# Four graph layers in one kernel: layer 1's node stage dealt out anew between ScalarE, VectorE and PSUM, and layer 3's output stored in chunks

## The edit

In layer 1's node stage the division by the degree goes from one VectorE instruction for a chunk to seven ScalarE instructions, placed after the move of the chunk's fifth tile; the squares of the means go to a PSUM bank in place of two SBUF buffers; that bank is taken from the products, which have three in place of four, and a product waits for the bank of three tiles before it (`y_read`, `m - 2` in place of `m - 3`). In the norm ScalarE takes five tiles of a block of fourteen and VectorE nine (eight and six before). In layer 3's node stage the gathers read the list of indices itself, through a ring of four chunks, without windows and loops; each chunk's output is stored when it is done, and the store of the whole at the end is dropped.

```diff
-        def fetch(pool, table, win, R, win_ready, fetched):
-            def one(j, q):
-                pool.wait_ge(win_ready, j * 2 + q + 1)
-                pool.sem_inc(pool_passed, 1)
-                for k in range(CH):
-                    pool.indirect_dma_start(R[:, q, k, :], None, table,
-                                            bass.IndirectOffsetOnAxis(win[:, q, k:k + 1], 0)).then_inc(fetched[q], 16)
-            chunks(pool, one)
-        def window(eng, win, index, j, q, win_ready):
-            eng.tensor_copy(win[:, q, :], index[:, bass.ds((j * 2 + q) * CH, CH)]).then_inc(win_ready, 1)
...
             spreads, normed_act = sem("pn_spreads"), sem("pn_normed_act")
-            y_bank = (2, 3, 6, 7)
+            y_bank, squares_of = (2, 3, 6), bank[7][:, 0:CH * F].rearrange("p (k f) -> p k f", f=F)
             WIDE = 2 * CH
             WIDES = NT // WIDE
-            BY_ACT = 8
+            BY_ACT = 5
             SHIFT_OF = CH * P
...
                 R = tmp("R", [P, RING, CH, 4 * F])
-                ms = tmp("ms", [P, 2, CH, F])
                 aT = tmp("aT", [P, 2, 2, P])
...
-                        def means(c):
-                            q = c % RING
-                            dve.wait_ge(fetched[q], (c // RING + 1) * (CH * 16))
-                            dve.tensor_tensor(R[:, q, :, 0:P], R[:, q, :, 0:P],
-                                              col["rdeg"][:, nodes(c)].unsqueeze(2).broadcast_to([P, CH, P]), ALU.mult
-                                              ).then_inc(mean_done, 1)
...
                             dve.wait_ge(ms_done, c + 1)
-                            dve.tensor_tensor(dev, dev, ms[:, c % 2, :, :], ALU.subtract).then_inc(var_done, 1)
+                            dve.tensor_tensor(dev, dev, squares_of, ALU.subtract).then_inc(var_done, 1)
                             dve.wait_ge(var_done, c * 2 + 1)
...
                                 wait(dve, y_read, m - 2)
-                                dve.scalar_tensor_tensor(accs[:, m % 3, :], bank[y_bank[m % 4]][:, F:2 * F],
+                                dve.scalar_tensor_tensor(accs[:, m % 3, :], bank[y_bank[m % 3]][:, F:2 * F],
                                                          col["amp"][:, m:m + 1], bias[:, :], ALU.mult, ALU.add
...
                                 dve.wait_ge(y_1, k + 1)
-                                dve.scalar_tensor_tensor(accs[:, k % 3, :], bank[y_bank[k % 4]][:, 2 * F:3 * F],
+                                dve.scalar_tensor_tensor(accs[:, k % 3, :], bank[y_bank[k % 3]][:, 2 * F:3 * F],
                                                          col["att"][:, k:k + 1], accs[:, k % 3, :], ALU.mult, ALU.add
...
                                 dve.wait_ge(y_2, k + 1)
-                                dve.scalar_tensor_tensor(Y[:, k, :], bank[y_bank[k % 4]][:, 0:F],
+                                dve.scalar_tensor_tensor(Y[:, k, :], bank[y_bank[k % 3]][:, 0:F],
                                                          col["has"][:, k:k + 1], accs[:, k % 3, :], ALU.mult, ALU.add
...
                         dve.wait_ge(signed, 1)
-                        means(0)
                         variance(0)
...
                             linear(m, 0, CH)
-                            if m == 3:
-                                means(1)
-                            elif m == 5:
+                            if m == 5:
                                 variance(1)
...
                             c = m // CH + 1
-                            if m % CH == 3 and c < NCH:
-                                means(c)
-                            elif m % CH == 5 and c < NCH:
+                            if m % CH == 5 and c < NCH:
                                 variance(c)
...
                             pe.wait_ge(aT_done, m + 1)
-                            wait(pe, y_read, m - 3)
+                            wait(pe, y_read, m - 2)
                             for h in range(2):
-                                mm = pe.matmul(bank[y_bank[m % 4]][:, 0:3 * F], aT[:, m % 2, h, :], W[:, h, :],
+                                mm = pe.matmul(bank[y_bank[m % 3]][:, 0:3 * F], aT[:, m % 2, h, :], W[:, h, :],
                                                start=h == 0, stop=h == 1)
...
                     def _(act):
+                        def means(c):
+                            q = c % RING
+                            act.wait_ge(fetched[q], (c // RING + 1) * (CH * 16))
+                            for k in range(CH):
+                                m = c * CH + k
+                                mean = act.activation(R[:, q, k, 0:P], R[:, q, k, 0:P], ACT.Copy,
+                                                      scale=col["rdeg"][:, m:m + 1])
+                            mean.then_inc(mean_done, 1)
...
                             act.wait_ge(mean_done, c + 1)
-                            wait(act, var_done, (c - 1) * 2)
-                            act.activation(ms[:, c % 2, :, :], R[:, c % RING, :, 0:F], ACT.Square).then_inc(ms_done, 1)
+                            wait(act, var_done, c * 2 - 1)
+                            act.activation(squares_of, R[:, c % RING, :, 0:F], ACT.Square).then_inc(ms_done, 1)
...
+                        means(0)
                         squares(0)
...
                                 y_squares(c - 1)
-                            if m % CH == 5 and c + 1 < NCH:
+                            if m % CH == 4 and c + 1 < NCH:
+                                means(c + 1)
                                 squares(c + 1)
...
-            wl, win_ready, fetched, u = sem("gn_wl"), sem("gn_win"), sems("gn_fetched", 2), sem("gn_u")
+            RING = 4
+            wl, fetched, u = sem("gn_wl"), node_rows, sem("gn_u")
             t_done, aT_done, h_done, hid_done, o_done, x_done, unit_row = (
                 sem("gn_t"), sem("gn_aT"), sem("gn_h"), sem("gn_hid"), sem("gn_o"), sem("gn_x"), sem("gn_unit"))
+            stored = sem("stored")
             sets = ((0, 4), (4, 3))
...
                     return st.enter_context(nc.sbuf_tensor(unique(name), shape, dt))
-                win = tmp("win", [P, 2, CH], I32)
-                R = tmp("R", [P, 2, CH, F])
+                R = tmp("R", [P, RING, CH, F])
                 U = tmp("U", [P, 2, CH, F])
...
                             sp.dma_start(t[:, :], d).then_inc(wl, 16)
+                        for c in range(NCH):
+                            nodes = slice(c * CH, c * CH + CH)
+                            sp.wait_ge(x_done, c * 2 + 2)
+                            sp.dma_start(out[:, nodes, :], X[:, nodes, :]).then_inc(stored, 16)
+                        sp.wait_ge(stored, NCH * 16)
...
                     def _(pool):
-                        fetch(pool, r3, win, R, win_ready, fetched)
+                        for c in range(NCH):
+                            wait(pool, u, (c - RING) * 2 + 1)
+                            for k in range(CH):
+                                m = c * CH + k
+                                pool.indirect_dma_start(R[:, c % RING, k, :], None, r3,
+                                                        bass.IndirectOffsetOnAxis(end_i[:, m:m + 1], 0)
+                                                        ).then_inc(fetched[c % RING], 16)
...
                     def _(dve):
-                        def inputs(j, q):
-                            c = j * 2 + q
-                            nodes = bass.ds(c * CH, CH)
-                            dve.wait_ge(fetched[q], j * (CH * 16) + CH * 16)
+                        def inputs(c):
+                            q, nodes = c % 2, slice(c * CH, c * CH + CH)
+                            earlier = 2 * len(range(c % RING, NCH, RING))
+                            dve.wait_ge(fetched[c % RING], (earlier + c // RING + 1) * (CH * 16))
                             wait(dve, t_done, c * 2 - 2)
-                            dve.tensor_tensor(U[:, q, :, :], R[:, q, :, :],
+                            dve.tensor_tensor(U[:, q, :, :], R[:, c % RING, :, :],
                                               col["has"][:, nodes].unsqueeze(2).broadcast_to([P, CH, F]), ALU.mult
                                               ).then_inc(u, 1)
-                            window(dve, win, end_i, j + 1, q, win_ready)
                             dve.wait_ge(u, c * 2 + 1)
...
-                        def outputs(j, q):
-                            c = j * 2 + q
+                        def outputs(c):
                             for h, (first, count) in enumerate(sets):
-                                a = bass.ds(c * CH + first, count)
+                                a = slice(c * CH + first, c * CH + first + count)
                                 dve.wait_ge(o_done, c * 2 + h + 1)
...
-                        for q in range(2):
-                            window(dve, win, end_i, 0, q, win_ready)
```

(20 more changed lines are left out.)

## The program it belongs to

```python
# layer 1: sums s, s2, max mx, min mn and degree deg over the edges of each node
mean = s / degc
var = jax.nn.relu(s2 / degc - mean * mean)
std = jnp.sqrt(var + EPS_STD)
agg = jnp.where(has, jnp.concatenate([mean, mx, mn, std], axis=1), 0.0)
amp = agg * (logD / AVG_D_LOG)
att = agg * jnp.where(has, AVG_D_LOG / jnp.maximum(logD, 1e-12), 0.0)
x = jnp.concatenate([agg, amp, att], axis=1) @ W + b
mu, v = jnp.mean(x, axis=0), jnp.var(x, axis=0)
x = h + jax.nn.relu(gamma * (x - mu) / jnp.sqrt(v + EPS_BN) + beta)
...
# layer 3, after the sum over the edges
h = (1.0 + eps) * x + aggregated
h = jax.nn.relu(h @ W1.T + b1)
return h @ W2.T + b2
```

## Where the time went without the edit

| what | value |
|---|---|
| median of 3 runs | 7409.28 us |
| profiled execution, its own time | 7388.76 us |
| span of its trace | 7387.0 us |
| layer 1's node stage, first gather to last table store issued | about 3017 to 3232 us of the span |
| in it: transposes, products and sums of 14 chunks | 3030.90 to 3170 us |
| in it: norm by blocks | 3173 to 3232 us |
| layer 3's node stage, from its first transfer to the end | 7238 to 7387 us |
| a chunk of it, from one first VectorE instruction to the next (7358.04 to 7367.17) | 9.13 us |
| POOL busy in the span | 69% |
| PE busy in the span | 36% |

### Its profile

The page is one execution under the profiler, slowest core; times in us unless marked ns, Lnnn a source line. Parts: engine busy times, 40 slices in busy tenths (PEclk is TensorE's granted clock), DMA queues, the critical chain, the costliest instruction groups (busy, mean ns, idle before and its releaser), DMA issues. The chain is left out here.

```text
span 7387.0 us, 116673 instructions
## 1 busy us (share of the span) xinstructions
PE 2633.8 (36%) x10228; PEld 2012.7 (27%) x10228; DVE 3004.5 (41%) x8400; ACT 572.5 (8%) x2290; POOL 5092.7 (69%) x5491
## 2 busy tenths in 40 slices
PE   0000844444444444610000000000176666666667
PEld 0000424333333333510000000000155555554554
DVE  9986865444444444542222222222332332333322
ACT  0001841000000000230000000000000000000001
POOL 5206657777777777637777777777777777777776
PEclk6555975555555555755555555555555555555555
DMA  1002014444444444312222222222222222222221
GB/s 45 11 19 65 0 45 142 133 128 133 130 130 130 134 128 135 125 45 56 55 55 54 55 55 54 56 54 51 48 71 69 69 68 68 69 68 68 69 68 45
DMA packets 398229, 554.90 MB, mean 75 GB/s; under 512 B 146901, under 2 KB 249299, under 8 KB 396214
## 3 DMA queue, kind: packets, MB, share of 16 engines
q1 hardware_dynamic: 214264, 362.95, 13.6%
q0 software_dynamic: 163968, 180.43, 13.1%
q10 hardware_dynamic: 19104, 4.02, 0.3%
HBM read 217.16 MB, written 326.61 MB: 74 GB/s over the span
## 5 line engine op out<-in xcount | busy, mean ns | idle before, releaser
L1895 POOL DMA_INDIRECT G<-htab,row_src x1526 | 1452.4, 952 | 554.3 <-issue 463.2
L1445 POOL DMA_INDIRECT G<-htab,row_dst x1526 | 1456.6, 955 | 534.2 <-issue 456.6
L2059 POOL DMA_INDIRECT G<-htab,row_dst x1526 | 1451.7, 951 | 465.3 <-issue 464.7
L1932 DVE SCALAR_TENSOR_TENSOR Wo<-Wo,gate_src,G 128x64 f32<-128x64 f32 x1526 | 435.5, 285 | 1468.2 <-DMA G<-htab,row_src 1292.7
L1514 DVE SCALAR_TENSOR_TENSOR Wo<-Wo,gate_dst,bank 128x128 f32<-128x128 f32 x1568 | 537.9, 343 | 1107.9 <-DMA r<-Wo 874.5
L1465 PE MATMUL bank<-G,minus 128*128 128x128 f32 (+1 forms) x1568 | 549.6, 454 | 1102.5 <-DVE Wo L1518 819.5
L2075 PE MATMUL bank<-We,attr 33*128 33x64 f32 x3136 | 770.9, 424 | 0.0
L2075 PEld LDWEIGHTS bank<-We,attr 33*128 33x128 f32 x3136 | 697.5, 325 | 208.9 <-issue 208.9
L1465 PEld LDWEIGHTS bank<-G,minus 128*128 128x128 f32 x1568 | 410.7, 322 | 1206.9 <-issue 885.8
L1309 PE MATMUL bank<-ident,Wo 128*128 128x128 f32 (+1 forms) x4 | 1.4, 414 | 1937.8 <-PEq L1887 1923.9
L2079 PE MATMUL bank<-G,ident 128*128 128x256 f32 (+1 forms) x784 | 469.6, 702 | 533.3 <-DMA G<-htab,row_dst 533.2
(11 more groups left out here) (344 smaller groups left out, 3398.9 us busy)
## 6 DMA issues: line engine op xcount, KB each, us to landing
r<-Wo SPq DMA_DIRECT2D x392, 512.0 KB
GR<-htab ACTq DMA_DIRECT2D x9408, 0.2 KB
GR<-htab SPq DMA_DIRECT2D x6720, 0.2 KB
r<-Wo SPq DMA_DIRECT2D x784, 128.0 KB
G<-htab,row_dst POOLq DMA_INDIRECT x3052
attr<-attrT SPq DMA_DIRECT2D x392, 64.0 KB
G<-htab,row_src POOLq DMA_INDIRECT x1526
X<-x SPq DMA_DIRECT2D x1, 3136.0 KB, 11.2
```

The costliest lines, as they stand in the source:

```text
L1445: pool.indirect_dma_start(G[:, r, k, :], None, htab[0], bass.IndirectOffsetOnAxis(by_dst["row"][:, t:t + 1], 0)).then_inc(gathered[r], 16)
L1895: pool.indirect_dma_start(G[:, r, k, :], None, htab[1], bass.IndirectOffsetOnAxis(by_src["row"][:, t:t + 1], 0)).then_inc(gathered[r], 16)
L1932: dve.scalar_tensor_tensor(Wo[:, b, k, :], before_it, by_src["gate"][:, bass.ds(n * GRP + k, 1)], row, ALU.mult, ALU.add).then_inc(sum_don ...
L2059: pool.indirect_dma_start(G[:, r, k, :], None, htab[2], bass.IndirectOffsetOnAxis(by_dst["row"][:, t:t + 1], 0)).then_inc(gathered[r], 16)
```

## Forecast, written ahead of the run

Product and VectorE alternating in layer 1's node stage set the pace: 54 us lost, gains of 6.5, 6.5 and some 4, so 37 us slower, 7446 us; with a possible clock loss, 7453 us predicted, 7430 to 7505.

## Timing with the edit

New time over old: 1.0044, so close to no change.

| | us |
|---|---|
| before, median of 5 runs of this comparison | 7408.41 (7401.93 to 7410.34) |
| after, median of 5 runs | 7439.20 (7433.92 to 7449.72) |
| ratio | 1.0044, 95% interval 1.0032 to 1.0055 |
| profiled execution after, its own time / its span | 7441.9 / 7440.0 |

The account below looks back on a forecast made before the run.

Parts of the forecast that it names:

- this mechanism: Layer 1's node stage: with three banks product and VectorE alternate, about 1.65 us per tile in place of 0.87, 13.0 per chunk.
- Loss in the chunks: Layer 1's node stage: 3.6 us more per chunk, 13 times, 47 us, plus 7 for first chunk and start: 54 us.
- The seven means on ScalarE hide behind the slower pace: Layer 1's node stage: seven means, at least 0.33 us each, stay hidden except at the chunk's edge.
- Norm split five to nine: Norm: three ScalarE instructions fewer per block, 0.33 us each, seven blocks, 6.5 us gained.
- Output stored by chunks: Layer 3's node stage, kernel's end: only the last small piece of the store stays, 6.5 us gained.
- Gathers without windows: Layer 3's node stage: gathers that need no windows gain some 4 us.
- 30 to 60 us more if the stage loses full clock: Layer 1's node stage: PE's busy share falls near 60%; losing full clock now and then adds 30 to 60 us.
- The rival of the forecast: Layer 1's node stage: VectorE frees banks early enough, chunk stays 9.4 us, only gains remain, 7392 us; faster given 0.07.

## Review

### Why the prediction was right, and which terms were off

The main cause of the slowdown, 31 us, is the wait that came with the fourth bank's loss. VectorE works on a product in three instructions, and the third, which frees a bank, is for the tile two back but stands behind the first instruction of the newest tile. With four banks this did not hold PE up. With three, PE waits 0.64 us for VectorE's work on the product just before, and VectorE 1.07 us for PE: 1.75 us from product to product in place of 0.87, 13.00 us per chunk of seven tiles in place of 9.39. With four banks and the old means restored, so that only the norm's split and layer 3's part of the change were left, the chunk took 9.39 us again and the kernel 7390 us; with three banks and the old means it took 13.01 us and 7439 us; with three banks and the freeing instruction moved to the front it took 9.06 us and 7388 us. The forecast named this mechanism and put it at 1.65 us per tile and 13.0 us per chunk. That the chunk came out to the tenth is partly luck: seven tiles at 1.65 us are 11.6 us and leave 1.4 for the chunk's edge, where the trace has 12.2 us and 0.8.

Term by term, the forecast against the traces of the two kernels:

- **Loss in the chunks: 54 us forecast, 49.4 measured.** The time per chunk was right. Thirteen chunks were charged at 3.6 us, and 7 us more for the first chunk and the start; the trace has eleven full steady chunks at 3.61 us (39.7), the last chunk with its sums at 3.9 and all that comes before the first steady chunk, where the forecast has 3.6 and 7, at 5.7. The 7 us were some 5 too many.
- **The seven means on ScalarE hide behind the slower pace: right.** Putting them back on VectorE, and nothing else, changed nothing (13.01 us per chunk, 7439 us). They take 2.14 us per chunk, 0.31 us each; the forecast said at least 0.33. A table of the Trainium skill (VectorE: DVE Perf Modes, section "The TRN2 errata — SBUF-src ops pay a fixed extra latency per instruction") gives a ScalarE instruction from SBUF to SBUF 224 cycles plus one per element at 1.2 GHz, an estimate of 0.29 us for 128 elements; the trace agrees, with 2.14 us for seven. What the forecast did not say is that the means are a cost of their own as soon as the bank's wait is gone: with four banks and the means on ScalarE a chunk took 10.65 us and the kernel 7404.5 us, 14.5 us more than with the means on VectorE.
- **Norm split five to nine: 6.5 us gain forecast, 7.0 measured** (61.20 to 54.24 us), three ScalarE instructions of 0.33 us less in each of seven blocks.
- **Output stored by chunks: 6.5 us forecast, 7.2 measured.** From the end of VectorE's last addition to the end of the span it was 9.5 us, and is 2.3 us.
- **Gathers without windows: 4 us gain forecast, none measured. This step failed.** From the first to the last chunk's first VectorE instruction layer 3's node stage took 117.64 us before and 118.16 after. The forecast gave no row for this term; it took the windows for a cost. Here is GpSimd's timeline before and then after, the gathers at a chunk's end, with the instruction of VectorE that was running when the last one began:

```profile
7357.71 0.95 POOL L1032 DMA_INDIRECT R<-r,win  x1 [0.30 <-issue]
7358.96 1.29 POOL L1032 DMA_INDIRECT R<-r,win  x1 [0.30 <-issue]
```

```profile
7371.66 0.95 POOL L2174 DMA_INDIRECT R<-r,end_i  x1 [0.30 <-issue]
7372.82 0.62 DVE L2186 TENSOR_TENSOR U<-R,col_has 128x448 f32<-128x448 f32 x1 [7.30 <-DMA R<-r,end_i]
7372.92 1.35 POOL L2174 DMA_INDIRECT R<-r,end_i  x1 [0.30 <-issue]
```

  The window is gone and the long gather is still there, 1.35 us in place of 1.29. GpSimd issues the gathers one after the other with 0.30 us between them in both, so it sets this stage's pace with or without the window. What goes with a long gather stands in the traces of the six kernels: each of the 43 gathers of this stage above 1.05 us began at least 0.045 us after an instruction of VectorE that was still running, and ended 0.82 to 0.83 us after that instruction did. Where VectorE's instruction began less than 0.045 us before the gather, or after it, the gather took 0.95 us, as here with four banks and the means on ScalarE, layer 3 unchanged:

```profile
7330.22 0.95 POOL L2175 DMA_INDIRECT R<-r,end_i  x1 [0.30 <-issue]
7330.25 0.63 DVE L2187 TENSOR_TENSOR U<-R,col_has 128x448 f32<-128x448 f32 x1 [6.91 <-DMA R<-r,end_i]
```

  In that trace one gather of 98 was long, and the stretch that took 117.64 us before took 114.77; in the five kernels with the new layer 3 it took 114.77 to 118.16. So the term is worth 0 to 3 us here, by where VectorE's instruction falls, and no row shows a cost of the copy itself. No run moved that instruction on purpose.
- **30 to 60 us more if the stage loses full clock: it did not.** The granted clock was 1.00 over ten chunks at a PE busy share of 72% (the forecast: near 60%), and 0.50 over the long stretch of layer 3's edges at 69%, before and after alike. The forecast set these shares side by side, one at full clock and one at half; the last section says why they can't be compared so. This term added 7 us to the point forecast, 7453 us, half of the 14 us by which it lay above the measured median, and it is why the range reached up to 7505 us; the sum without it, 7446 us, was 7 us off.

The rival of the forecast, that VectorE would free the banks early enough and only the gains would remain (7392 us), did not hold for the change as it was made; it is what the kernel does once the freeing instruction comes first: 7388 us.

### What to carry to other kernels

How many buffers a ring needs depends on where the freeing instruction stands in its engine's queue: a release for an old tile that is queued behind a wait for the newest one holds its buffer for a whole round longer. Put the release first, and here three PSUM banks do more than four did (9.06 against 9.39 us per chunk; four with the release first were not run). And when one wait hides another, undo one part at a time: with the banks restored, the means on ScalarE, which cost nothing in the changed kernel, gave back all of the 14.5 us that norm and store had gained.

### What the runs showed that I had not expected

- Fewer banks were faster than before: 9.06 us per chunk with three banks and the release first, 9.39 with four and the release last. (The times of the whole kernels, 7388.18 and 7390.05 us, are too close to tell them apart.) Here are the windows over ten chunks, first of the kernel that has only the norm's split and layer 3's part of the change, then of the one with three banks and the release first (columns: stretch, its length, busy us and instructions of PE, PEld, DVE, ACT, POOL, granted clock, DMA share, GB/s):

```profile
3068.13:3162.02 93.89, 80.82 (x461) 66.72 (x461) 64.76 (x240) 41.80 (x100) 70.76 (x69) 1.00 0.34 98
```

```profile
3072.26:3162.84 90.58, 81.40 (x461) 67.01 (x461) 64.81 (x241) 41.94 (x100) 67.38 (x69) 1.00 0.35 102
```

  The work is the same. The gain is at the chunk's edge, as VectorE's timeline shows, again first of the one and then of the other (the variance of the next chunk is the subtraction, R from R and the squares):

```profile
3075.10 0.28 DVE L1636 SCALAR_TENSOR_TENSOR accs<-bank,col_amp,bias 128x64 f32<-128x64 f32 x1 [0.20 <-PE bank L1750]
3075.30 0.27 DVE L1642 SCALAR_TENSOR_TENSOR accs<-bank,col_att,accs 128x64 f32<-128x64 f32 x1
3075.49 0.27 DVE L1648 SCALAR_TENSOR_TENSOR HY<-bank,col_has,accs 128x64 f32<-128x64 f32 x1
3075.69 0.61 DVE L1627 TENSOR_TENSOR R<-R,ms 128x448 f32<-128x448 f32 x1
```

```profile
3079.29 0.28 DVE L1647 SCALAR_TENSOR_TENSOR accs<-bank,col_amp,bias 128x64 f32<-128x64 f32 x1 [0.26 <-PE bank L1749]
3079.49 0.61 DVE L1626 TENSOR_TENSOR R<-R,bank 128x448 f32<-128x448 f32 x1
```

  With the release last the variance starts 0.59 us after the first instruction on the sixth tile, because two instructions for older tiles follow that one; with the release first they are done by then and it starts 0.20 us after it. Counted from the chunk's first transpose (the start of each window above) the variance starts after 7.56 us and after 7.23. Variance, root and the next chunk's transposes wait for one another there, so these 0.33 us come off every chunk.
- Busy shares at different clocks can't be compared: 72% ran at full clock and 69% at half, but a product's four matmuls took 0.89 us at full clock and 1.49 at half, so at full clock the 69% would be some 40%, an estimate by that ratio. After the change the node stage's granted clock was 0.58 from 3062 to 3070 us, and 1.00 from 3070 us on, although PE then idled 0.64 us before most products. It fell during a wait of PE of 2.27 us at the end of the first chunk. That is not the change's: before it the clock was 0.50 from 3041.3 to 3048.1 us, and fell during a wait of 2.62 us at the same place. The rows after the change, that wait and a product at half clock:

```profile
3062.25 0.69 PE L1764 MATMUL bank<-acc,ones 128*128 128x64 f32 x2 [2.27 <-DVE acc L1646]
...
3065.70 1.49 PE L1736 MATMUL bank<-W,aT 128*128 128x192 f32 x4
```

  The edge stage stayed at 0.50 from 5600 to 7200 us. The Trainium skill (TensorE: Matmul & The Clock Gate, section "Part 1: The HAM clock gate") knows two levels, 1.2 and 2.4 GHz, and names idling as what sends the clock to the lower one; the rows agree with the levels (0.50 and 1.00) and with a fall while PE idles.
- A source that moved from two SBUF buffers to one PSUM bank cost nothing by itself: ScalarE's squares took 0.55 us into the bank and 0.58 us into SBUF, and VectorE's subtraction of them 0.61 us from either.
